# A two-part graph network on one core: blocks without GpSimd's drain, semaphore-only barriers after the clearing of semaphores

**Trace summary.** One profiled execution on the slowest core, in us unless ns is written; L12 is line 12 of the kernel. 1 busy time (PEld: TensorE's weight loads), 2 busy tenths in 40 slices (PEclk: granted clock), 3 DMA queues, 4 the chain that ended last, 5 costly groups with the idle time before them and its releaser, 6 DMA issues. The chain is left out here.

```text
span 2678.2 us, 48188 instructions
## 1 busy us (share of the span) xinstructions
PE 1846.9 (69%) x9807; PEld 1542.2 (58%) x9807; DVE 1722.4 (64%) x6274; ACT 1185.3 (44%) x3751; POOL 1991.7 (74%) x1974
## 2 busy tenths in 40 slices
PE   5776889269888887999999956555656544444343
PEld 4665677257777775888888845554555432323232
DVE  6886999446666665898998966666666633333332
ACT  6887999311111112777887834443334411010100
POOL 7777777767777775777777757776777677777777
PEclk9999999689999998999999976766666655555555
DMA  9999888334444433445544446665455432222221
GB/s 219 265 263 219 298 302 298 113 115 136 130 133 134 130 126 106 133 155 162 162 155 150 153 152 204 204 204 157 148 157 163 143 87 77 77 77 77 76 77 49
DMA packets 268515, 414.01 MB, mean 155 GB/s; under 512 B 53504, under 2 KB 141342, under 8 KB 268372
## 3 DMA queue, kind: packets, MB, share of 16 engines
q1 hardware_dynamic: 200226, 324.80, 39.0%
q0 software_dynamic: 62784, 85.13, 12.2%
q10 hardware_dynamic: 5362, 2.57, 0.5%
HBM read 250.01 MB, written 180.46 MB: 161 GB/s over the span
## 5 line engine op out<-in xcount | busy, mean ns | idle before, releaser
L946 PE MATMUL r_y_ps<-w,r_ht_masked 128*128 128x256 f32 x3136 | 751.6, 383 | 0.0
L1164 PE MATMUL c_t_ps<-ident,state 128*128 128x128 f32 x588 | 250.2, 425 | 556.4 <-DMA state<-h_table,slot_idx 433.1
L1111 DVE TENSOR_TENSOR_SCAN c_agg_t<-joins,c_agg_t,c_t_ps 128x128 f32<-128x128 uint8 x585 | 277.9, 475 | 525.8 <-PE c_t_ps L1166 520.8
L946 PEld LDWEIGHTS r_y_ps<-w,r_ht_masked 128*128 128x128 f32 x3136 | 572.5, 193 | 63.1 <-issue 0.2
L1047 POOL DMA_INDIRECT state<-h_table,slot_idx x392 | 421.1, 1074 | 139.4 <-issue 93.3
L1164 PEld LDWEIGHTS c_t_ps<-ident,state 128*128 128x128 f32 x588 | 113.1, 192 | 643.7 <-DMA state<-h_table,slot_idx 509.0
L1144 ACT ACTIVATE c_shift<-gb,isd_col 128x128 f32<-128x128 f32 x588 | 179.9, 386 | 447.1 <-DVE c_res L1119 437.5
L1173 PE MATMUL c_p_ps<-gw,c_agg_t 128*128 128x128 f32 x1176 | 344.6, 394 | 6.1 <-DVE c_out_h L1129 6.0
L889 ACT ACTIVATE r_odd<-r_y_ps,odd_col 128x128 f32<-128x128 f32 x392 | 143.9, 367 | 416.8 <-PE r_y_ps L946 415.1
L1173 PEld LDWEIGHTS c_p_ps<-gw,c_agg_t 128*128 128x128 f32 x1176 | 293.9, 307 | 12.2 <-DVE c_agg_t L1111 8.5
L778 DVE SCALAR_TENSOR_TENSOR r_msg<-r_a_ps,join_col,r_msg 128x128 f32<-128x128 f32 x390 | 136.1, 349 | 224.6 <-PE r_a_ps L939 220.0
(11 more groups left out here) (117 smaller groups left out, 4019.8 us busy)
## 6 DMA issues: line engine op xcount, KB each, us to landing
h_table<-h_ring SPq DMA_DIRECT2D x196, 256.0 KB, 4.5
c_edge<-in_edge SPq DMA_DIRECT2D x84, 448.0 KB
x_ring<-in_x SPq DMA_DIRECT2D x98, 256.0 KB
p_table<-p_out_ring SPq DMA_DIRECT2D x98, 256.0 KB
result<-res_ring SPq DMA_DIRECT2D x98, 256.0 KB
r_pair_bc<-pairs SPq DMA_DIRECT2D x56, 448.0 KB
c_res<-h_table SPq DMA_DIRECT2D x56, 448.0 KB
h_table<-c_out_h SPq DMA_DIRECT2D x56, 448.0 KB
```

The costliest lines, as they stand in the source:

```text
L946: last = nc.tensor.matmul(y_ps[s][:, 0:2 * P], ht_masked[:, (j - Y) % 7, q, :], w[:, 2 * q:2 * q + 2, :].rearrange("c r o -> c (r o)"), st ...
L1111: nc.vector.tensor_tensor_scan(along(agg_t[:, s, :], n), along(self.joins[:, n * P:(n + 1) * P], n), along(t_ps[s][:, 0:P], n), agg_t[:, p ...
L1164: nc.tensor.matmul(t_ps[s][:, 0:P], state[:, n, :], self.ident[:, :], start=True, stop=False, is_transpose=True)
```

**Starting point.**

| | us |
|---|---|
| Time, median of 3 (lowest to highest) | 2677.77 (2676.6 to 2678.57) |
| Profiled execution | 2679.91 |
| Its span | 2678.2 |
| POOL (GpSimd) busy | 1991.7 (74%) |
| PE (TensorE) busy | 1846.9 (69%) |
| DVE (VectorE) busy | 1722.4 (64%) |

**Reference program.**

```python
h = jnp.maximum(_layernorm(x), 0.0)
# part 0, twice (relational layer; the first with residual and relu)
xw = jnp.einsum('nc,rco->rno', h, W)          # 8 edge types
agg = segment_sum(xw[et, src], dst, N)
out = h @ SW + agg                            # (+ h, relu) + b
x = x + part0(h)
h = jnp.maximum(_layernorm(x), 0.0)
# part 1, three times (graph convolution; the first two with residual and relu)
agg = segment_sum(h[src] + edge_fea, dst, N)
rst = (agg @ W + b) * inv_sqrt_deg            # (+ h, relu)
x = x + part1(h)
```

**Change tried.** The three `Block` calls are given `no_gpsimd_drain=True`: all engines but GpSimd still drain at the block's end, and the barrier there uses semaphores alone. The barrier in `free`, behind the clearing of the semaphores, becomes one of semaphores alone too, with no DRAIN on any engine. The clearing itself stays as it was. All waits on the semaphores of the DMAs inside the blocks stay.

```diff
     def free(self, sems):
 
         self.nc.clear_and_free_semaphores(sems)
-        self.nc.all_engine_barrier()
+        self.nc.all_engine_barrier(sem_only=True)
...
             ctx.callback(self.free, sems)
-            block = ctx.enter_context(nc.Block())
+            block = ctx.enter_context(nc.Block(no_gpsimd_drain=True))
...
             ctx.callback(self.free, sems)
-            block = ctx.enter_context(nc.Block())
+            block = ctx.enter_context(nc.Block(no_gpsimd_drain=True))
...
             ctx.callback(self.free, sems)
-            block = ctx.enter_context(nc.Block())
+            block = ctx.enter_context(nc.Block(no_gpsimd_drain=True))
```

**Forecast.** The engine reaching the barrier last at six stage ends was taken to decide the change's effect: 7.9 + 4.0 + 0.5 = 12.4 us off 2677.8 us gives 2665.4 us, 0.46% faster; range 2663 to 2677.8 us.

**Effect.** Run time went down by 0.51%.

| | before | after |
|---|---|---|
| Time, median of 5 (lowest to highest), us | 2677.53 (2675.89 to 2678.57) | 2664.30 (2658.87 to 2667.32) |
| Span of the profiled execution, us | 2678.2 | 2663.4 |
| Granted clock, mean | 0.807 | 0.808 |

The ratio after to before is 0.9949, with a 95% interval from 0.9934 to 0.9963. Of 2677.53 us that is 13.7 us less, between 9.9 and 17.7 us.

A forecast was written before the change was run, and what follows sets the result against it.

The forecast's parts named there:

- a drain on the path: Ends of the dense stage and of the kernel: GpSimd comes last, so its DRAIN delays the end, 7.9 and 4.0 us.
- The four hidden drains: Ends of both relational layers and first two convolutions: GpSimd's drain ends before SyncE arrives, so removing it brings nothing.
- The allowance for the second barrier: Barrier behind the clearing at six ends: its drains, 0.2 us in all, with the hand-overs around them, allowed 0.5 us.
- The way to the other side: Drain ahead of clearing semaphores takes over the 7.9 and 4.0 us: 2677.3 us, no change; about one chance in three.
- a way to a slower kernel: The drain's bookkeeping falls on the next stage's gathers, more dearly; no row seen for it; slower given 0.04.

**Why the prediction was right.**

**Where the gain comes from.** The main cause is GpSimd's long DRAIN at the end of a block, at the two of six stage ends where GpSimd came last: 7.916 us at the end of the dense stage and 3.972 us at the end of the kernel, 11.9 us together. With the drain left out at these two ends alone, and with barriers of semaphores alone, the kernel took 2667.42 us against 2679.93 us before, a ratio of 0.9962 (0.9947 to 0.9978). With it left out at the four other ends alone it took 2678.97 us, ratio 0.9997 (0.9985 to 1.001).

**That a drain on the path costs what its record says.** In the kernel before, GpSimd passed its last branch of the dense stage at 534.3 us, the record of the drain starts at 534.5 us, and at 542.4 us, its end, the barrier's semaphores follow; its last gather had ended at 532.4 us, so all of the 7.9 us delayed the barrier. Six long drains put where all other engines stood still had records of 35.6 us in sum, and the kernel took 33.0 us more than with the same six empty blocks without them (2701.97 against 2668.95 us). Within the noise of some us the exposed price is the sum of the records. The Trainium skill, "Perfetto Trace Analysis", section "Sequencer-only Instruction (DRAIN, etc)", says that the profiler starts the record of such an instruction once its semaphores are satisfied. No run here shows a drain that waited for a semaphore; in the dense stage there is no room for such a wait, with 0.2 us between the branch and the record.

**The four hidden drains.** At the ends of the two relational layers and of the first two convolutions the prediction compared the drain's end with the time at which SyncE arrived, and took these four drains as free. That held, in the relational layers with 9.0 and 16.6 us to spare (1039.5 against 1048.5 us, and 1538.4 + 10.6 = 1549.0 against 1565.6 us). In the convolutions the margin was small: these are GpSimd's and SyncE's drains of the kernel before, L975 from 2130 to 2142 us.

```profile
L975 POOLq DRAIN  x1: 25344/25344/25344, 2110.5 to 2110.5; - x1
...
L975 SPq DRAIN  x1: 7/7/7, 2136.6 to 2136.6; - x1
```

The drain ended at 2135.8 us, 0.8 us ahead of SyncE, and so it was at the first convolution's end too (1845.2 against 1846.0 us). The second convolution had only been taken to be like the first; its rows bear it out. In the two other kernels that kept these drains the convolutions' margins were 0.7 to 1.9 us.

The prediction took these records of 10.6 to 25.3 us as they stood and did not ask what was in them; for the sum only their ends mattered. They held mostly gathers that GpSimd still had to execute: in the first convolution the drain began at 1820.9 us, GpSimd's last gather ended at 1837.2 us, and the drain 7.9 us behind it. With a drain put where all other engines stood still, the same end had a record of 7.885 us.

**The allowance for the second barrier.** The prediction gave 0.5 us to the drains and hand-overs of the second barrier. Nothing of that size is to be seen in the rows: from SyncE's last drain to the end of the second barrier the four other ends took 1.0, 1.0, 0.8 and 0.7 us before and after, and the kernel before with this barrier alone changed took 2679.63 us against 2679.93 us, ratio 1.0002 (0.9991 to 1.0012), an interval in which 0.5 us could not be told from nothing. At the two exposed ends the rows fell by 12.0 us, of which the two drains are 11.9 us. So this term was too large: the rows show about 0.1 us. The time came out near the forecast without this term: measured 13.7 us less (9.9 to 17.7), forecast 12.4 us, of which 11.9 us are the two drains.

**The way to the other side.** The prediction gave one chance in three to the case that the drain ahead of the clearing of semaphores takes the work over, and thought that it had been short only because a long drain had just run. It did not take it over: with no long drain anywhere it took 0.086 to 0.224 us, against 0.103 to 0.223 us before. With the full barrier put back behind the clearing as well, whose drains took 0.040 to 0.052 us, the kernel took 2665.54 us against 2679.93 us, ratio 0.9952. The short drains are short also with no long one ahead of them. A row of before could not tell this, since every short drain there came behind a long one.

**What is left.** The two spans differ by 14.8 us, and the two ends account for 12.0 us of it. The rest lies inside the stages and looks like the spread between executions. GpSimd passed the last branch of the dense stage at 534.3 us before and 537.3 us after, and at 533.2 to 537.0 us in six other kernels with the same dense stage. From the first stage's barrier to SyncE's drain the first relational layer took 504.8 us before and 503.4 us after, but also 504.2 us where the drains were left out at the four hidden ends only, and 504.8 us where all long drains were left out and the second barrier was full. The second relational layer was shorter in the kernel after, 514.4 against 516.1 us, and just as short, 514.4 us, in a kernel that kept all long drains. In these stages nothing is seen to go with the drain. The last convolution, from the barrier ahead of it to GpSimd's last branch, took about 535.7 to 536 us in the three kernels with a long drain hidden at the end of the block ahead, and about 534.8 to 535.5 us in the five others; whether these tenths belong to the drain or to the spread stays open. The spread can be larger: the second convolution took 294.8 us with six empty blocks added and 288 to 290 us in the seven other kernels. The prediction named a way to a slower kernel, the drain's work falling on the next stage's gathers at a higher price. It is not to be seen: in the kernel after, the five stages behind an end without the drain were 0.1 to 1.7 us shorter than before.

**What to carry to other kernels.**

Look at every barrier for who comes last. Leaving out GpSimd's drain at the end of a block gained its record where GpSimd was that engine (11.9 us at two ends here) and nothing that could be measured where another engine arrived later, however long the record (up to 25.3 us here). And do not price the drain from a record that overlaps GpSimd's own gathers; look for the end of the last gather. Of the convolutions' 24 to 25 us only the 7.9 us behind it were the drain's own, and 7.9 us it was when nothing else ran. In this kernel GpSimd's program waits for its DMAs itself at both exposed ends, and those waits stayed; the gain is not had by dropping them.

**What the runs showed of the hardware.**

- GpSimd's long drain took 3.97 to 3.99 or 7.89 to 7.92 us when it began after GpSimd's last gather had ended and the core's other engines stood still, the same to 0.03 us in all traces at the same end (7.916 us at the end of the dense stage in each of them that has it there). The number of gathers and scatters does not set which: 392 in the dense stage, 7.9 us; 392 in each relational layer and in the last convolution, 4.0 us; 196 in each of the first two convolutions, 7.9 us. What does stays open.
- It is not work that gets done while GpSimd is idle. With six extra drains, put where all other engines stood still, GpSimd had executed its last gather 9.4 to 21.6 us before the drain began at four of the ends, and the drain took its full 4.0 or 7.9 us.
- GpSimd's sequencer starts the drain while gathers that it has handed on are still being executed, and the record then spans them: it lasted 9.0 to 25.3 us at these ends. Its end came 4.2 to 4.5 us behind the last gather in the relational layers and 7.9 us behind it in the first two convolutions, in all twelve records of the three kernels that have them.
- Three kinds of record on GpSimd are named DRAIN: that of the block's end, that ahead of the clearing (0.09 to 0.22 us) and that of the full barrier (0.03 to 0.05 us). Only the first is long. Whether the stages' data would need the long drain in a kernel without waits on its last gathers was not tried.
